# A graph layer on 16 graphs: x loaded from ScalarE's queue, Z's chunks reordered, weights' remainders waited for singly

## What was changed

x of graph 3 and later is asked for by ScalarE: of graph 3 behind the first at_hi chunks of graph 1, of graph g + 3 right behind yt_hi of graph g. In Z the whole chunk goes ahead of the last split one. In the first graph each relation of x waits for its own remainders; in the second, one relation of x goes ahead of the transpose of the sums.

```diff
@@ -277,12 +277,6 @@
                     sp.dma_start(blocks[g % 3][q * Q:(q + 1) * Q], blocks_d[g][q]).then_inc(blocks_in[g % 3], 16)
 
             def load_x(g, halves=(0, 1)):
-                after(sp, x_lo_done, g - 3)
-                after(sp, xt_tr, g - 2)
-                after(sp, xb_done, g - 2)
-                after(sp, z_mm, g - 2)
-                if g in (3, 4):
-                    sp.wait_ge(y_mm, g - 2)
                 for e in halves:
                     sp.dma_start(xs[g % 3][e:P:2], x_d[g][e]).then_inc(x_in[g % 3], 16)
 
@@ -311,7 +305,6 @@
                 if g + 3 < GRAPHS:
                     load_a(g + 3)
                     load_blocks(g + 3)
-                    load_x(g + 3)
                 if g > 0:
                     store(g - 1)
 
@@ -328,6 +321,16 @@
                 after(act, at_tr, C * (g - 3))
                 for q in ON_SCALAR:
                     act.dma_start(blocks[g % 3][q * Q:(q + 1) * Q], blocks_d[g][q]).then_inc(blocks_in[g % 3], 16)
+            def load_x(g):
+                act.wait_ge(x_lo_done, g - 3)
+                act.wait_ge(xt_tr, g - 2)
+                act.wait_ge(xb_done, g - 2)
+                act.wait_ge(z_mm, g - 2)
+                if g in (3, 4):
+                    act.wait_ge(y_mm, g - 2)
+                for e in range(2):
+                    act.dma_start(xs[g % 3][e:P:2], x_d[g][e]).then_inc(x_in[g % 3], 16)
 
             def split_a(g, j):
                 if g == 0:
@@ -434,6 +437,7 @@
             for k in AHEAD:
                 split_at(1, k)
 
+            load_x(3)
             for g in range(1, GRAPHS):
                 more = g + 1 < GRAPHS
                 if g == 1:
@@ -459,6 +463,8 @@
                 if more:
                     split_a(g + 1, 3)
                 split_y(g)
+                if g + 3 < GRAPHS:
+                    load_x(g + 3)
                 if more:
                     for k in AHEAD:
                         split_at(g + 1, k)
@@ -828,10 +834,13 @@
                 pe.wait_ge(x_lo_done, g)
                 pe.wait_ge(sum_rows_done, C * g)
                 for n, j in enumerate(SPLIT_Z):
+                    last = n == len(SPLIT_Z) - 1
+                    if last:
+                        for k in WHOLE_Z:
+                            pe.matmul(z_ps[:], xs[g % 3][:, k, :], a[g % 3][:, k, :], start=False, stop=False)
                     pe.wait_ge(a_lo_done, len(SPLIT_Z) * (g - 1) + n + 1)
-                    product(z_ps[:], x_parts(g, j), (a_hi[g % 2][:, j, :], a_lo[g % 2][:, n, :]), n == 0, False)
-                for j in WHOLE_Z:
-                    op = pe.matmul(z_ps[:], xs[g % 3][:, j, :], a[g % 3][:, j, :], start=False, stop=j == WHOLE_Z[-1])
+                    op = product(z_ps[:], x_parts(g, j), (a_hi[g % 2][:, j, :], a_lo[g % 2][:, n, :]), n == 0, last)
                 op.then_inc(z_mm, 1)
 
             def y_first_whole(g):
@@ -854,12 +863,14 @@
                                  k == SPLIT_Y_GPSIMD[-1])
                 op.then_inc(y_mm, 1)
 
-            def x_relations(g):
+            def x_relations(g, numbers=range(len(X_RELS))):
                 pe.wait_ge(xt_lo_done, g + 1)
-                if g == 0:
-                    pe.wait_ge(w_lo_done, 2)
-                    pe.wait_ge(at0_lo_done, len(X_RELS))
-                for q, r in enumerate(X_RELS):
+                for q in numbers:
+                    r = X_RELS[q]
+                    if g == 0:
+                        pe.wait_ge(at0_lo_done, q + 1)
+                        pe.wait_ge(w_lo_done, min(q + 1, 2))
 
                     after(pe, max_done, maxima(g - 1, len(X_RELS) + q))
                     product(rel_bank(q)[:], (w_hi[:, r, :], w_lo[:, r, :]), (xt_hi[g % 2][:], xt_lo[g % 2][:]),
@@ -960,8 +971,13 @@
                     y_first_whole(g)
                 else:
                     y_first_split(g)
-                transpose_sums(g)
-                x_relations(g)
+                if g == 1:
+                    x_relations(g, (0,))
+                    transpose_sums(g)
+                    x_relations(g, (1, 2))
+                else:
+                    transpose_sums(g)
+                    x_relations(g)
                 y_last_split(g)
                 finish(g)
             for h in range(2):
```

## The program it belongs to

```python
def _L0_gnn_ref(features, A1, A2, W, W_edges, b):
    ...
    A_fwd = [A1, A2, shifted]
    A_list = A_fwd + [jnp.swapaxes(a, 1, 2) for a in A_fwd]
    A_list.append(eye)
    A = jnp.stack(A_list, axis=0)
    HW = jnp.einsum('bnf,rfo->rbno', features, W[:, :F]) + jnp.einsum('rd,rdo->ro', W_edges, W[:, F:])[:, None, None, :]
    AHW = jnp.einsum('rbnm,rbmo->rbno', A, HW)
    out = jnp.max(AHW, axis=0) + b
    return out
x = _layernorm(x + _L0_gnn_ref(x, adj, adj, L0_gnn_W, L0_gnn_W_edges, L0_gnn_b), axis=-1)
```

## Baseline

| | |
|---|---|
| median of 3 runs | 216.73 us (216.72 to 218.27) |
| profiled execution, its time | 217.85 us |
| its span, granted TensorE clock | 215.9 us, 0.99 |
| PE, weight loads | 205.9 us (95%), 153.3 us (71%) |
| DVE, ACT, POOL | 192.4 (89%), 171.6 (79%), 178.3 us (83%) |
| DMA | 42.39 MB, mean 196 GB/s |
| the queue of SyncE, of ScalarE, as shares of 16 engines' time | 66.0%, 23.4% |

### Its profile

The page is one execution under the profiler, slowest core; times in us unless marked ns, Lnnn a source line. Parts: engine busy times, 40 slices in busy tenths (PEclk is TensorE's granted clock), DMA queues, the critical chain, the costliest instruction groups (busy, mean ns, idle before and its releaser), DMA issues. The chain is left out here.

```text
span 215.9 us, 3945 instructions
## 1 busy us (share of the span) xinstructions
PE 205.9 (95%) x949; PEld 153.3 (71%) x949; DVE 192.4 (89%) x404; ACT 171.6 (79%) x464; POOL 178.3 (83%) x233
## 2 busy tenths in 40 slices
PE   7999999899999999999999999999999999999980
PEld 3777756577778777777778777777778777777760
DVE  2686989989999999999998999999999999999782
ACT  3678599689899898889899888989899888977421
POOL 4357699997999989898998979898998989896803
PEclk9999999999999999999999999999999999999996
DMA  5999999999999989989999989999999964101011
GB/s 154 262 299 289 315 273 181 259 228 256 264 283 272 222 188 222 205 225 221 239 189 239 212 189 237 190 225 187 268 187 237 213 122 100 49 0 49 2 52 49
DMA packets 60086, 42.39 MB, mean 196 GB/s; under 512 B 2786, under 2 KB 51810, under 8 KB 60064
## 3 DMA queue, kind: packets, MB, share of 16 engines
q1 hardware_dynamic: 42192, 32.35, 66.0%
q10 hardware_dynamic: 17728, 9.54, 23.4%
q0 software_dynamic: 144, 0.26, 0.5%
HBM read 37.94 MB, written 4.19 MB: 195 GB/s over the span
## 5 line engine op out<-in xcount | busy, mean ns | idle before, releaser
L659 POOL TENSOR_TENSOR a_lo<-a,a_hi 128x512 fp32r<-128x512 f32 x45 | 58.1, 1306 | 1.8 <-ACT a_hi L339 1.6
L347 ACT ACTIVATE at_hi<-at 128x512 fp32r<-128x512 f32 x60 | 37.4, 627 | 7.5 <-DVE at L483 7.4
L339 ACT ACTIVATE a_hi<-a 128x512 fp32r<-128x512 f32 x64 | 40.1, 628 | 2.4 <-DMA a<-in_adj_dram 1.5
L483 DVE STREAM_TRANSPOSE at<-blocks 128x512 f32<-128x512 f32 x60 | 39.1, 690 | 0.3 <-DMA blocks<-in_adj_dram 0.3
L667 POOL TENSOR_TENSOR at_lo<-at,at_hi 128x512 fp32r<-128x512 f32 x30 | 38.3, 1297 | 0.0
L528 DVE TENSOR_TENSOR best<-rel_ps,best 128x512 f32<-128x512 f32 x47 | 32.2, 686 | 3.5 <-PE rel_ps L822 0.3
L525 DVE SCALAR_TENSOR_TENSOR best<-rel_ps,c_col,best 128x512 f32<-128x512 f32 x32 | 24.0, 750 | 4.4 <-ACT best L392 2.2
L400 ACT ACTIVATE o<-t,shift,rstd 128x128 f32<-128x128 f32 x60 | 24.6, 484 | 0.4 <-POOL shift L713 0.4
L820 PE MATMUL y_ps<-at_hi,x_hi 128*128 128x512 f32 x58 | 23.9, 412 | 0.0
L489 DVE TENSOR_TENSOR at_lo<-at,at_hi 128x512 fp32r<-128x512 f32 x28 | 23.1, 865 | 0.0
L383 ACT ACTIVATE sum_rows<-z_ps,masks 128x128 fp32r<-128x128 f32 x64 | 20.2, 382 | 3.3 <-PE z_ps L816 2.1
(11 more groups left out here) (143 smaller groups left out, 512.6 us busy)
## 6 DMA issues: line engine op xcount, KB each, us to landing
a<-in_adj_dram SPq DMA_DIRECT2D x29, 512.0 KB, 6.9
blocks<-in_adj_dram SPq DMA_DIRECT2D x30, 256.0 KB, 8.7
blocks<-in_adj_dram ACTq DMA_DIRECT2D x30, 256.0 KB, 9.7
xs<-in_x_dram SPq DMA_DIRECT2D x30, 128.0 KB, 8.9
out_dram<-o SPq DMA_DIRECT2D x30, 128.0 KB, 3.8
a<-in_adj_dram SPq DMA_DIRECT2D x4, 128.0 KB, 4.6
a<-in_adj_dram ACTq DMA_DIRECT2D x4, 128.0 KB, 5.9
a<-in_adj_dram ACTq DMA_DIRECT2D x1, 512.0 KB, 10.7
```

Of the source, the lines that this page charges most:

```text
L339: act.activation(a_hi[g % 2][:, j, :], a[g % 3][:, j, :], ACT.Copy, accum_out=sums[g % 2][:, j:j + 1]).then_inc(a_hi_done[j], 1)
L347: act.activation(at_hi[g % 2][:, k, :], at[g % 2][:, k, :], ACT.Copy, accum_out=sums[g % 2][:, C + k:C + k + 1]).then_inc(at_hi_done, 1)
L483: dve.transpose(at[g % 2][:, k, :], blocks[g % 3][:].rearrange("p i (h k e) -> p k i h e", k=C, e=2)[:, k]).then_inc(at_tr, 1)
L659: pool.tensor_tensor(a_lo[g % 2][:, SPLIT_Z.index(j), :], a[g % 3][:, j, :], a_hi[g % 2][:, j, :].bitcast(F32), ALU.subtract).then_inc(a_l ...
```

## Measured

Change in run time: +3.6%.

The changed kernel took 225.61 us (median of 4 runs, 224.02 to 226.60), the kernel before on the same chip 216.97 us (216.72 to 218.27). The ratio is 1.036, with a 95% interval of 1.031 to 1.041: 3.6% slower. The profiled execution of the changed kernel took 226.33 us, with a span of 224.5 us and a granted TensorE clock of 0.995.

What follows compares the result with a forecast made beforehand. TensorE was taken as the bound from about 45 to 200 us, so only its early idle time could be saved: 1.0 + 0.3 = 1.3 us, and 216.7 - 1.3 = 215.4 us, range 213.7 to 217.2.

Steps and rivals of the forecast that it cites:

- The gains in the first graphs: TensorE's idle time in the first three graphs: 1.0 us waiting for x and 0.3 us ahead of Z would go.
- the two that were left out of the sum: TensorE's waits for the weights' remainders, 0.5 us, and the sums' parts, 0.4 us: mostly become a wait for a_lo, counted none.
- TensorE as the bound: From about 45 to 200 us TensorE bounds, 13.00 us busy in 13; the change makes that work no shorter.
- ScalarE takes the issues without TensorE noticing: Later graphs, behind yt_hi: two issues at about 0.9 us a pair fit ScalarE's 1.76 us idle in 13, costing nothing.
- The way to slower: Later graphs: issues cost ScalarE about 3.1 us a pair, some 0.3 us behind per graph, about 219 us; chance 0.14.

## Looking back

### Why the prediction was wrong

The forecast was 215.4 us, within 213.7 to 217.2; the kernel took 225.61 us, 3.6% more than before. The main cause is shown: the issues of x made ScalarE's a_hi late, so a_lo (a's remainder, on GpSimd) fell beside at_lo (that of a's transpose, on VectorE) and slowed it. The pair of at_lo went from 1.53 to about 2.3 us, and each graph from 12.23 to 12.85 us, 5.6 us over nine graphs, in which VectorE's busy time grew by 5.8 us. With GpSimd's a_lo alone moved to a later place, ScalarE's list as changed, a graph took 12.29 us and the ratio to before was 1.0005.

**The gains in the first graphs.** The forecast counted 1.0 us of TensorE's wait for the fourth graph's x and 0.3 us of its wait for a_lo ahead of Z. Both waits are gone from the trace, and so are the two that were left out of the sum, 0.5 and 0.4 us; no wait for a_lo took their place. In all five kernels with x asked for by ScalarE the wait for x is gone; in the three with x on SyncE it was 1.0 us, 3.7 us and too short to be listed. That the waits could be had is borne out; that 1.3 us of it reaches the end is shown by no run. With the loss taken out by a later a_lo the ratio was 1.0005 (0.9965 to 1.0045), and 1.3 of 216.7 us would make it 0.994; 0.06 us more in each graph took a part of that.

**TensorE as the bound.** The forecast read 13.00 us of TensorE against 12.40 us of VectorE in 13 us, called TensorE the bound, and set no price on a slower VectorE. That reading failed. VectorE's rows followed each other without a wait, and what was missing from 13 us lay in gaps of about 0.1 us between them. With at_lo longer, VectorE stayed full at about 12.5 us of 13 and TensorE fell to 12.62.

**ScalarE takes the issues without TensorE noticing.** This is the step that failed: the sum put it at nothing, and it cost 0.62 us in each graph. The price of a pair was put at 0.9 us and measured 1.2 us in most graphs; set against 1.76 us of ScalarE's idle time in 13, that looked harmless. But about half of the idle time lay ahead of yt_hi (0.84 us, waiting for Y), and the issues came behind it: ScalarE stood for 0.9 us more, then was late with everything up to a_hi. With the same issues moved ahead of yt_hi the ratio was 1.006 instead of 1.036.

**The way to slower.** It was named as ScalarE falling behind at 3.1 us a pair, with 219 us. The place was right, the price and the mechanism were not: at 1.2 us a pair, the time was not lost because ScalarE fell behind. With a_hi put ahead of the normalization the same gap of 0.88 us stood and the ratio was 1.001. The loss was in what the late a_hi set off on two other engines. With 0.95 us of idle work on ScalarE and no transfer moved, the kernel before got slower too, by a ratio of 1.019.

In the eighth graph the first chunk of at_lo ended 0.55 us after a_lo's end in both traces, whether it had taken 0.93 or 1.58 us, so it does not get done while a_lo runs. In the seventh graph of the changed kernel, where at_lo had begun first, a_lo took 1.68 us instead of 1.29. The Trainium skill, SBUF — State Buffer, section "SBUF: two separate sides", says that VectorE and GpSimd share a pair of ports as an exclusive lock, held for a whole instruction, and that a VectorE operation with two SBUF inputs needs it against a GpSimd operation that reads SBUF. The trace agrees: at_lo has both inputs in SBUF, and VectorE's transposes, with one input, took 1.31 us a pair beside a_lo and 1.30 us in the last graph, where GpSimd stood idle for most of that time.

The Trainium skill, DMA: Bandwidth & Descriptors, section "Issuing engines are not separate DMA queues", says that issuing from several engines saves only the sequencer's time, which is usually small beside the transfer. The trace agrees as to size, 1.23 us a pair beside a median of 7.4 us from issue to landing; yet this time decided the outcome, as it was taken from an engine with work behind it.

What stays open: 2.5 of the 8.6 us between the two profiled executions lie ahead of the fifth graph. There ScalarE waited 2.3 us for the third graph's a, which made VectorE and then TensorE wait for 3.1 and 2.7 us. SyncE had asked for that a at 19.0 us instead of 16.7, ahead of any moved transfer (x of the fourth graph was asked for at 25.1 us). The five kernels with x on ScalarE came to the fifth graph's zt_hi at 62.7 to 67.3 us, and the three with x on SyncE at 64.8, 64.9 and 68.8 us. So this part is not put down to the change. Nor is it shown why the move alone gave 1.026 (1.018 to 1.034) and the whole change 1.036 (1.031 to 1.041), where all the rest without the move gave 1.001.

### What to carry to other kernels

An instruction that costs an engine a microsecond is priced by what stands behind it in that engine's list, and by what the late results then run beside, not by the engine's idle share: put issues ahead of a wait that is there anyway. Before an engine's phase is moved, list which VectorE operations with two SBUF inputs will then meet GpSimd's, above all where VectorE has no wait in its rows; reordering GpSimd's list can be enough to part them. Two engines can both be full, and 12.4 of 13 us with no wait between the rows is full.

### What the hardware showed that was not expected

Two issues of 128 KB each took ScalarE's queue 1.23 us and kept ScalarE from its next activation for 0.89 us; asked for 1.5 us earlier, while ScalarE waited for Y, they kept it from nothing. A VectorE subtraction of 0.65 to 0.69 us took 1.58 us when a GpSimd subtraction had begun 0.26 us ahead of it, while GpSimd's own duration stayed at 1.29 us. When the VectorE subtraction had begun 0.11 us ahead, it took 0.65 us and the GpSimd one 1.68.
